# Moving weight preparation between input casts, merging a pair of transposes, and giving the first weight conversion to GpSimd, ahead of a long quantized MLP

## The diff under test

VectorE now prepares D_vec first, then centres `wa`, copies the identity, casts the first x tiles and puts its work on `wcm` between the casts of tiles 1 to 6; the load of `wcm` is issued behind the first load of x. TensorE does the two groups of spreading matmuls after tiles 1 and 5 of the first pass and starts B seven tiles behind; at the end two of the late B tiles come before the product with `g_sb`, five after it. The token sums of A and C go into one 35-row tile (rows 0 to 2 and 32 to 34), so eight transposes replace sixteen. The factor r1 times r2 is spread from one column per token group. GpSimd clears three tiles and converts the first weight unit, which ScalarE did.

```diff
+LAG = 7
-    rowa = sbe("rowa", [3, T], F32)
-    rowc = sbe("rowc", [3, T], F32)
+    rows = sbe("rows", [35, T], F32)
 # sync
-            y.dma_start(wcm_f[:, :], wcmt_d[:, :]).then_inc(wcm_in, 16)
             for q in range(NX):
                 y.dma_start(x_v[...], u_v[...]).then_inc(x_in[q], 16)
+                if q == 0:
+                    y.dma_start(wcm_f[:, :], wcmt_d[:, :]).then_inc(wcm_in, 16)
 # gpsimd: t3w's two loads go from the start to here; t3c and rows are cleared at the start
             for lvl in range(8):
                 butterfly(lvl)
+            g.dma_start(t3w[0:64, :], wcm_d[:, :]).then_inc(t3w_in, 16)
+            g.dma_start(t3w[64:65, :], dvr_d[:, :]).then_inc(t3w_in, 16)
+            g.wait_ge(qt_mm, 1)
+            g.memset(wt_sb[:, :], 0.0).then_inc(wt_zero, 1)
+            g.wait_ge(raw_in[0], 16)
+            for b in range(4):
+                g.tensor_scalar_add(wblk(-2, b), raw_sb[0][:, b * WB:(b + 1) * WB],
+                                    -128.0).then_inc(conv0[0], 1)
 # tensor: wcm_mean() and wdv_mean() stood before the loop over k
+                if k == LAG:
+                    t.wait_ge(wdv_cent, 1)
...
-                if k == 4:
+                if k == 1:
+                    wcm_mean()
+                if k == 5:
+                    wdv_mean()
+                if k == 7:
                     t3c_tiles(0)
-                if k == 6:
+                if k == 9:
                     t3c_tiles(1)
-                if k == 8:
+                if k == 11:
                     gram()
-                if k == 10:
+                if k == 12:
                     state_t()
-                if k == 12:
+                if k == 14:
                     state_g()
-                if k >= 6:
-                    pass_b(k - 6)
-            for k in range(KC - 6, KC):
+                if k >= LAG:
+                    pass_b(k - LAG)
+            for k in range(KC - LAG, KC - 5):
                 pass_b(k)
 # the two g_sb matmuls, then:
+            for k in range(KC - 5, KC):
+                pass_b(k)
...
             for i in range(8):
-                t.matmul(PA[:, i * 6:i * 6 + 3], rowa[:, i * 128:(i + 1) * 128],
-                         ident[0:3, 0:3], start=True, stop=True)
-                mm = t.matmul(PA[:, i * 6 + 3:i * 6 + 6], rowc[:, i * 128:(i + 1) * 128],
-                              ident[0:3, 0:3], start=True, stop=True)
+                mm = t.matmul(PA[:, i * 35:(i + 1) * 35], rows[:, i * 128:(i + 1) * 128],
+                              ident[0:35, 0:35], start=True, stop=True)
 # scalar: dv_sb's load is issued first; zx is written after xhk(1) and xhk(4); no convert0 of unit 0
 # vector: dvq, wa, wc and dsum of D_vec, then wbr as before, then
             cast(0)
+            cast(1)
+            v.wait_ge(wcm_in, 16)
+            stack_sum(wcm_f, wcm_sum)
+            cast(2)
+            v.wait_ge(wcm_mm, 1)
+            centre(wcm_v, wcm_v, H, wcm_cent)
+            cast(3)
+            v.wait_ge(wcm_cent, 1)
+            v.tensor_copy(wb_v[:, :, 64:128], wcm_v).then_inc(wq1_done, 1)
             v.wait_ge(wq1_done, 1)
             v.tensor_mul(wcm_v, wcm_v, dv...).then_inc(wdv_done, 1)
-            cast(1)
+            cast(4)
             v.wait_ge(wdv_done, 1)
             stack_sum(wcm_f, wdv_sum)
-            cast(2)
+            cast(5)
             v.wait_ge(dsum_mm, 1)
             v.tensor_scalar_mul(ndm[:, :], PS[:, 64:66], -1.0).then_inc(ndm_done, 1)
             v.wait_ge(wdv_mm, 1)
             centre(wb_v[:, :, 0:64], wcm_v, H + 64, wdv_cent)
-            for k in range(3, KC):
+            for k in range(6, KC):
                 cast(k)
...
-            v.tensor_copy(st6[:, :], PA[:, 0:48]).then_inc(stat, 1)
+            v.tensor_copy(st6[:, :], PA[:, 0:280]).then_inc(stat, 1)
...
+            coef(0)
             v.wait_ge(r_done, 2)
             v.tensor_copy(rcol[:, 8:16], r2).then_inc(rc_done, 1)
-            v.tensor_mul(wt_v[:, :, 0:64], r1.unsqueeze(2)..., r2.unsqueeze(2)...).then_inc(wt_done, 1)
+            v.tensor_mul(rcol[:, 16:24], r1, r2).then_inc(wt_done, 1)
```

More of the change, by code:

```diff
@@ L87, in build_nc @@
     early = ExitStack()
-    with nc.sbuf_tensor("wt_sb", [128, 8 * 128], BF16) as wt_sb:
+    with nc.sbuf_tensor("wt_sb", [128, 8 * 64], BF16) as wt_sb:
         pass
@@ L120, in build_nc @@
     ndm = sb("ndm", [128, 2], F32)
-    st6 = sb("st6", [128, 8 * 6], F32)
+    st6 = sb("st6", [128, 8 * 35], F32)
     sm = sb("sm", [128, 12 * 8], F32)
-    rcol = sb("rcol", [128, 2 * 8], BF16)
+    rcol = sb("rcol", [128, 3 * 8], BF16)
     t3x = sb("t3x", [128, T], BF16)
@@ L144, in build_nc @@
     att_in = sem("att_in")
+    dv_in = sem("dv_in")
     t3w_in = sem("t3w_in")
@@ L152, in build_nc @@
     zero_set = sem("zero_set")
+    wt_zero = sem("wt_zero")
     bfly = sem("bfly")
@@ L202, in build_nc @@
     r2_cp = sem("r2_cp")
+    sa_mm = sem("sa_mm")
     sx_mm = sem("sx_mm")
@@ L216, in build_nc @@
     xt_done = sem("xt_done")
-    conv0 = sem("conv0")
+    conv0 = [sem("conv0_0"), sem("conv0_1")]
     conv = sem("conv")
@@ L346, in _ @@
                 if u < NR + 2:
-                    y.wait_ge(conv0, 4 * (u - NR + 1))
+                    y.wait_ge(conv0[u - NR], 4)
                 else:
@@ L373, in _ @@
         def _(g):
-            g.dma_start(t3w[0:64, :], wcm_d[:, :]).then_inc(t3w_in, 16)
-            g.dma_start(t3w[64:65, :], dvr_d[:, :]).then_inc(t3w_in, 16)
+            g.memset(t3c[64:128, :], 0.0).then_inc(zero_set, 1)
+            g.wait_ge(zero_set, 1)
+            g.memset(t3c[96:97, :], 1.0).then_inc(zero_set, 1)
+            g.memset(rows[:, :], 0.0).then_inc(zero_set, 1)
             g.dma_start(gs_sb[:, :], gsc_d[:, :]).then_inc(scl_in, 16)
@@ L379, in _ @@
             g.wait_ge(ones_set, 1)
+            g.wait_ge(zero_set, 3)
             g.affine_select(ident[:, :], onesf[:, :], pattern=[[1, 128]], base=0,
@@ L382, in _ @@
                             fill=0.0).then_inc(ident_set, 1)
-            g.wait_ge(zero_set, 1)
             g.dma_start(t3c[64:65, :], dvr_d[:, :]).then_inc(t3c_in, 16)
@@ L439, in _, with wcm_mean, wdv_mean @@
             t.matmul(PS[:, 0:64], onesf[:, :], wsum[:, :], start=True, stop=True).then_inc(wbr_mm, 1)
[L440 to L447, removed]
+            def wcm_mean():
+                t.wait_ge(wcm_sum, 1)
+                t.matmul(PS[:, H:H + 64], onesf[:, :], wsum[:, :],
+                         start=True, stop=True).then_inc(wcm_mm, 1)
+            def wdv_mean():
+                t.wait_ge(dsum_done, 2)
+                t.matmul(PS[:, 64:66], onesf[:, :], dsum[:, :],
+                         start=True, stop=True).then_inc(dsum_mm, 1)
+                t.wait_ge(wdv_sum, 1)
+                t.matmul(PS[:, H + 64:H + 128], onesf[:, :], wsum[:, :],
+                         start=True, stop=True).then_inc(wdv_mm, 1)
             def t3c_tiles(half_of):
@@ L478, in state_g @@
             def state_g():
-                t.wait_ge(att_in, 32)
+                t.wait_ge(att_in, 16)
                 t.wait_ge(qt_cp, 1)
@@ L565, in _ @@
             spread(PX, lambda i: rcol[:, 8 + i:9 + i].to_broadcast([128, 128]), r2_mm)
+            t.wait_ge(wt_done, 1)
+            spread(PS[0:64, :], lambda i: rcol[:, 16 + i:17 + i].to_broadcast([128, 64]), sa_mm)
             t.wait_ge(wt_done, 3)
-            spread(PS, lambda i: wt_sb[:, i * 128:(i + 1) * 128], sx_mm)
+            spread(PS[64:128, :], lambda i: wt_sb[:, i * 64:(i + 1) * 64], sx_mm)
             t.wait_ge(t3c_in, 16)
@@ L601, in _ @@
                     if k == 1:
-                        t.wait_ge(conv0, 4)
+                        t.wait_ge(conv0[0], 4)
                         t.wait_ge(r1_cp, 2)
                     std(k - 1, 0)
-            t.wait_ge(conv0, 8)
+            t.wait_ge(conv0[1], 4)
             for k in range(KC):
@@ L693, in _ @@
         def _(s):
+            s.dma_start(dv_sb[:, :], dv_d[:, :]).then_inc(dv_in, 16)
             s.dma_start(af_sb[:, :], af_d[0:1, :].to_broadcast([64, 32])).then_inc(af_in, 16)
@@ L696, in _ @@
             s.dma_start(wcr_sb[:, :], wcr_d[:, :]).then_inc(att_in, 16)
-            s.dma_start(dv_sb[:, :], dv_d[:, :]).then_inc(att_in, 16)
             s.wait_ge(ones_set, 3)
@@ L704, in _, with convert0 @@
                              AF.Square).then_inc(x_sq, 1)
-                if k in (6, 8):
-                    i = (k - 6) // 2
+                if k in (9, 11):
+                    i = (k - 9) // 2
                     s.wait_ge(t3c_mm, i + 1)
                     s.copy(t3c[0:64, i * T:(i + 1) * T], PS[0:64, :]).then_inc(t3c_cp, 1)
[L710 to L713, removed]
+            def convert0(b):
+                s.wait_ge(raw_in[1], 16)
+                s.activation(wblk(-1, b), raw_sb[1][:, b * WB:(b + 1) * WB], AF.Identity,
+                             bias=n128[:, :]).then_inc(conv0[1], 1)
             def rstd(i, var_sem):
@@ L724, in _ @@
```

(45 more changed lines are left out.)

## What the kernel has to compute

```python
def _layernorm(x, eps=1e-5):
    m = jnp.mean(x, axis=-1, keepdims=True)
    v = jnp.var(x, axis=-1, keepdims=True)
    return (x - m) / jnp.sqrt(v + eps)

def attn(u, A, W_b_rank, W_b_state, W_c_rank, W_c_model, D_vec):   # rank 64, 256 states
    state = u @ W_b_rank @ W_b_state
    state = butterfly(state, A)                    # 8 levels of 2x2 factors
    return state @ W_c_rank @ W_c_model + D_vec * u

def ffn(h, gate_w, gate_scale, up_w, up_scale, down_w, down_scale):
    Wg, Wu, Wd = [(w - 128.0) * s[:, None] for w, s in ...]        # weights 0..255
    return (silu(h @ Wg.T) * (h @ Wu.T)) @ Wd.T    # 2048 -> 8192 -> 2048

x = L0_attn_u                                      # (1, 8192, 2048), f32
x = x + attn(_layernorm(x), ...)
x = x + ffn(_layernorm(x), ...)
```

## Where the time went without the edit

| what | before |
|---|---|
| time, median of 3 runs | 1269.83 us (1269.52 to 1466.46) |
| profiled execution | 1269.84 us, its slowest core's span 1268.3 us |
| TensorE (PE) busy | 1227.3 us, 97% of the span |
| VectorE, ScalarE, GpSimd busy | 65%, 51%, 7% |
| chain that ended last | PE 96% |
| granted TensorE clock, 20 to 60 us | 1.00 |
| granted TensorE clock, 60 to 80 us | 0.50 |
| DMA share, 10 to 60 us, in stretches of 10 us | 0.98 to 1.03 |

### Its profile

The page is one execution under the profiler, slowest core; times in us unless marked ns, Lnnn a source line. Parts: engine busy times, 40 slices in busy tenths (PEclk is TensorE's granted clock), DMA queues, the critical chain, the costliest instruction groups (busy, mean ns, idle before and its releaser), DMA issues.

```text
span 1268.3 us, 17351 instructions; the slowest of 8 cores (1264.0 to 1268.3 us)
## 1 busy us (share of the span) xinstructions
PE 1227.3 (97%) x5662; PEld 556.0 (44%) x5700; DVE 819.0 (65%) x1310; ACT 642.7 (51%) x591; POOL 90.7 (7%) x113
## 2 busy tenths in 40 slices
PE   2979999999999999999999999999999999999998
PEld 0434444444444444444444444444444444444443
DVE  7387777776446777776545676676445677566454
ACT  2467454454655445355565444544656535545561
POOL 7000000000110000000111000000111000000111
PEclk9979999999999999999999999999999999999999
DMA  9911343334778233332777211111777111111665
GB/s 286 339 37 51 83 87 97 84 74 93 124 128 156 75 84 83 100 83 56 142 123 145 67 34 50 42 43 51 118 132 134 49 50 41 43 50 34 134 115 101
DMA packets 33767, 121.16 MB, mean 96 GB/s; under 512 B 3936, under 2 KB 4144, under 8 KB 33680
## 3 DMA queue, kind: packets, MB, share of 16 engines
q0 software_dynamic: 11472, 41.24, 21.1%
q1 hardware_dynamic: 21760, 78.65, 21.0%
q10 hardware_dynamic: 448, 0.15, 0.1%
HBM read 69.97 MB, written 50.33 MB: 95 GB/s over the span
## 4 chain that ended last, share of the span: by engine, by line
PE 96%; DVE 1%; DMA 1%; issue 1%; ACT 0%; ACTq 0%; DVEq 0%
PE bank L682 13%; PE bank L688 13%; PE bank L658 13%; PE bank L631 13%; PE bank L653 13%; PE bank L646 13%; PE bank L662 13%; PE bank L590 2%; DMA dv_sb<-dv_d 1%; PE bank L508 1%; PE bank L502 1%; PE bank L580 1%; PE bank L582 1%; PE bank L489 1%; PE bank L674 1%
## 5 line engine op out<-in xcount | busy, mean ns | idle before, releaser
L761 ACT ACTIVATE w<-raw,n 128x2048 f16<-128x2048 uint8 x188 | 366.0, 1998 | 0.0
L785 ACT COPY ts<-bank 128x512 f32<-128x512 f32 x94 | 55.1, 586 | 260.5 <-PE bank L631 260.5
L1107 DVE TENSOR_TENSOR ts<-bank,ts 128x512 f32<-128x512 f32 x93 | 64.3, 692 | 161.8 <-PE bank L646 161.8
L682 PE MATMUL bank<-xt,w 128*128 128x512 f16 x496 | 117.2, 379 | 0.0
L631 PE MATMUL bank<-xh,w 128*128 128x512 f16 x496 | 117.2, 379 | 0.0
L658 PE MATMUL bank<-xt,w 128*128 128x512 f16 x496 | 117.2, 379 | 0.0
L646 PE MATMUL bank<-xt,w 128*128 128x512 f16 x496 | 117.2, 379 | 0.0
L662 PE MATMUL bank<-xh,w 128*128 128x512 f16 x496 | 117.2, 379 | 0.0
L688 PE MATMUL bank<-xh,w 128*128 128x512 f16 x496 | 117.2, 379 | 0.0
L653 PE MATMUL bank<-xh,w 128*128 128x512 f16 x496 | 117.2, 379 | 0.0
L1114 DVE TENSOR_TENSOR ts<-bank,ts 128x512 f32<-128x512 f32 x93 | 64.3, 692 | 39.2 <-PE bank L653 39.0
(11 more groups left out here) (196 smaller groups left out, 1638.5 us busy)
## 6 DMA issues: line engine op xcount, KB each, us to landing
raw<-w_d SPq DMA_DIRECT2D x96, 512.0 KB, 4.1
out_d<-ts POOLq DMA_DIRECT2D x62, 512.0 KB, 7.8
x_sb<-u_in SPq DMA_DIRECT2D x8, 1024.0 KB, 22.1
out_d<-x_sb SPq DMA_DIRECT2D x16, 512.0 KB, 16.9
xs<-u_in SPq DMA_DIRECT2D x16, 512.0 KB, 5.2
out_d<-xs POOLq DMA_DIRECT2D x16, 512.0 KB, 5.6
sg_sb<-out_d SPq DMA_DIRECT2D x2, 512.0 KB, 9.3
out_d<-sg_sb SPq DMA_DIRECT2D x4, 256.0 KB, 3.4
```

Source lines behind the costliest of these rows:

```text
L682: mm = t.matmul(BD, wk(n, A22, k), mv(T4, k), start=False, stop=(k == NP - 1), skip_group_check=True)
L761: s.activation(w_sb[(n + 2) % NW][:, b * WB:(b + 2) * WB], raw_sb[(n + 2) % NR][:, b * WB:(b + 2) * WB], AF.Identity, bias=n128[:, :]).the ...
L785: s.copy(ts(n, P1), BA).then_inc(p1_cp, 1)
L1107: v.tensor_add(ts(n, U2), BB, ts(n, P1)).then_inc(u2_done, 1)
```

## Measured

Change in run time: -0.32%.

The changed kernel took 1266.35 us (median of 11 executions, lowest 1264.23), the kernel before 1269.72 us. Executions in which one die of the chip ran at a lower clock are left out of every comparison: without them the medians are 1265.4 and 1269.6 us, and the ratio is 0.9968 with a 95% interval of 0.9958 to 0.9979, about 4.1 us less (2.7 to 5.3). The execution profiled took 1266.35 us.

The account below looks back on a forecast made before the run. TensorE, on the chain that ended last for 96% of the span, was taken as the bound. About 5 us from the first pass plus 2.5 us from the tail made 7.5 us: 1262 us, 1253 to 1267 in 8 cases of 10.

Parts of the forecast that it names:

- What the first pass owes to VectorE: First pass before tile 6: some 14 us of VectorE work after the first x, A of tile 6 at about 31 us, against 36.43.
- The rest of the first pass: From A of tile 6 to the end of C: TensorE busy without a gap for 16.6 us, as before, with the same products.
- low case: First pass gains only 2 us if gaps between early tiles leave matmuls at 1.06 us a pair rather than 0.60.
- The transposes: In the tail: sixteen transposes took 5.2 us; eight with 35 columns should take about 3 us.
- The late B products: In the tail: five B tiles fill the wait for the copies of g2, worth about 0.7 us.
- The wider copy of the sums: In the tail: the copy of the token sums becomes wider and gives 0.2 us back.
- GpSimd's conversion: First weight unit converted on GpSimd: frees ScalarE where it mostly waited, so it brings almost nothing.
- The danger named: GpSimd's conversion too late for the first `std` matmul or slowing VectorE in the tail; with low first-pass clock, about 1273 us.
- the first term: The first pass as a whole: a gain of about 5 us, 7 if the clock is up by then.

## Review

### Why the prediction was right in direction and too large in size

The kernel took 1266.35 us against 1269.72, by the executions that can be compared 0.32% or about 4.1 us less, where 1262 us was forecast, with 1253 to 1267 as the range. The main cause of the small gain: on the slowest cores the first pass starts 12.5 us earlier, and all but 0.9 us of that is used up before the pass ends. VectorE's chain of casts and weight steps lets tile 6 begin only 3.6 us earlier, and at half clock TensorE then takes 19.4 us over what took 16.6. What is left, with 3.3 us from the merged transposes, is the gain. Filling TensorE's waits in that pass with matmuls that nothing reads brought the kernel to 1261.78 us, and leaving out two of VectorE's steps to about 1260 us, so both losses are shown.

- **What the first pass owes to VectorE: right in kind, 1.9 us too small.** The forecast had about 14 us of VectorE work left after the first x and A of tile 6 at about 31 us instead of 36.43. It came at 32.85 us (30 to 33 over the cores). That the pass can begin at about 14 us, once x has landed, came out on the slowest core (14.40 us), but not for that reason: x had landed by 12.63 us there, and VectorE came to the first cast without a wait for it, behind steps that began when D_vec's load had landed, at 7.88 us. After the first cast, from 13.36 to 27.33 us, VectorE was idle for only 0.9 us, and it then waited 2.73 us for a spreading matmul behind tile 5, which TensorE began at 29.37 us; with TensorE's waits filled it began at 27.89 us. With a multiplication and a sum of 3.5 us together left out, tile 6 came at 28.97 us.
- **The rest of the first pass: the step that failed.** The forecast said that from tile 6 TensorE would need 16.6 us, as before, since "the same products remain", and put the gain of the pass at 5 us. The products remained, but they took 19.4 us: TensorE had waited 7.2 us for casts between the short bursts of tiles 0 to 6 (10.6 us with the wait before tile 0), the granted clock read 0.51 from 24.80 to 32.85 us and 0.50 to 38.50 us, the lower of its two levels, 1.2 of 2.4 GHz, and a pair of products took 1.01 us instead of 0.60. With TensorE kept busy the way took 16.8 us. The forecast named this as its low case, worth 2 us, and did not take it as the likely one. The pass gained 0.9 us on the slowest cores and 2.5 us in the median of the cores. The Trainium skill's page "TensorE: Matmul & The Clock Gate", in "HAM oscillation — how this bites in real kernels", tells of a kernel whose TensorE falls back to the half clock in each wait for loads, so that each next burst starts slow. The trace here agrees in part: the waits are for casts, at most 2.58 us long after tile 0, and on the slowest core the clock fell once, behind several of them, not in each.
- **The transposes: right, and larger than said.** The forecast took 5.2 us down to about 3. They took 1.9 us on the slowest core. Merged alone in the kernel before, they brought 3.2 us; but the changed kernel with the sixteen put back was also 3.4 us under the kernel before, where both together bring 4.1. The parts overlap in part: sixteen transposes cost 3.7 us at full clock and 5.1 to 6.3 where the clock falls among them, and after the reordered pass it fell among them on two cores of eight instead of six. In the medians of the cores that is 0.7 us of the 2.5 us by which the parts exceed the whole. The rest is not settled: the 3.2 us have no interval, that of the 3.4 us is 2.0 to 4.7, and the slowest of eight cores sets the time; the cores are spread over 6.2 us in span in the changed kernel's profile, over 4.3 us before.
- **The late B products: right in kind, smaller.** Five B tiles removed the wait of 0.61 us for the copies of g2, but B is now seven tiles behind instead of six, and the extra tile takes its 0.4 us. From the late B (what is left of B when A and C have ended) to the first transpose it was 4.97 us before and 4.74 after; 0.7 was forecast. The wider copy of the sums took 0.45 us instead of 0.21, as forecast.
- **GpSimd's conversion: right.** It was said to bring almost nothing. Given back to ScalarE, the kernel took 1264.95 us, a ratio to the kernel before of 0.9966 against 0.9968. The danger named, that it comes too late (about 1273 us, given without a working), stayed away: it ended at 59.5 us, the first `std` matmul began at 73.4 us.
- **The sum.** Of 5 + 2.5 us forecast (the terms by themselves make 5.4 and 2.7), the pass gave 0.9 and what follows it 3.3 on the slowest cores. The error is the first term: 1.9 us at tile 6 and 2.7 us from there on. The forecast's low case for the pass with its 2.5 us for the tail makes 4.5 us, close to the 4.1 measured; that is partly luck, since the pass gave less than the low case and the tail more than was said.

### What to carry to other kernels

An earlier start is worth only what is left of it at the next point where everything meets: follow the slowest producer (here VectorE's casts and weight steps) from the new start to that point before crediting any of it. If the earlier work arrives in pieces, price TensorE also by the rows at half clock (here 1.01 us a pair up to 38.5 us), and take that case as a likely one. Filling the waits was worth 4 us here; holding the work back until it can run in one piece was not tried. When work is moved to the front, look at what it waits for: here D_vec's load, which landed at 4.9 to 8.4 us over the cores, now stands ahead of the whole chain. When a change has two parts, try each by itself: here 3.2 and 3.4 us alone made 4.1 us together.

### What the runs showed that was not expected

- Matmuls that nothing reads, 36 of 512 columns and four of 128, made the kernel 4 us faster.
- The clock fell in the middle of sixteen back-to-back transposes in which TensorE counts as busy all the time (1.87 us at 1.00, then 3.32 us at 0.51). Busy by the profile was not enough to hold the clock in this stretch.
- At the start the granted clock and the pace disagree: the stretch from 14.40 to 18.20 us reads 1.00, yet the pairs take 1.01 us, the pace that later goes with 0.50. Durations were the better guide.
- GpSimd took 11.42 us for four blocks that ScalarE converts in 1.13 to 1.15 us each, 2.9 us a block, at no cost to the end that the times show (1264.95 us with ScalarE, 1265.4 with GpSimd).
- VectorE's casts took 1.10 us while GpSimd's butterflies ran (at 23.61 us) and 0.67 us without them (at 45.61 us); the butterfly step beside the first took 1.41 us, where others took 0.61. The Trainium skill's page "SBUF — State Buffer", in "Who interferes with whom", says that when a VectorE instruction, such as a cast, runs in a mode that takes the pair of ports shared with GpSimd, whichever of the two issues first holds the pair for its whole instruction and the other waits; these durations agree with it. No run here took GpSimd's work away from the early casts to show it.
